# Attention and soft-tree kernel: the tree's transposes and what follows them a few slots later in the software pipeline

## The chip, the cores and the metric

The kernel runs on one core of a Trainium2 chip. The metric is the device time of one execution in microseconds (us). A core has a matrix engine (TensorE, in the profile PE, its weight loads apart as PEld), a vector engine (VectorE, DVE), an activation engine (ScalarE, ACT), a general one (GpSimd, POOL) and an engine that here only issues transfers (SyncE, SP). Each engine works off its own list of instructions in order; semaphores hold an instruction until another engine has done its part. An instruction that waits holds all that stand behind it on its engine.

## The reference

32 batches of 256 tokens of width 128, in float32, go through two sublayers, each between two layernorms and with a residual:

```python
x = x + _layernorm(attn(_layernorm(x), w_qkv, w_o))
x = x + _layernorm(ffn(_layernorm(x), Wq, routers, leaf_keys, leaf_values, Wout_w, Wout_b))

# attn: 16 heads of 8, causal
scores = jnp.einsum('bhsk,bhtk->bhst', Q, K) / sqrt(8)
probs = softmax(where(causal, scores, -inf))
out = jnp.einsum('bsd,md->bsm', concat(probs @ V), w_o)

# ffn: a soft binary tree of depth 8 over 256 leaves
gate = sigmoid((x @ Wq.T) @ routers.T)            # 255 inner nodes
for level in range(8):                            # product of branch probabilities
    lp = lp * [1 - g, g] of this level            # (tokens, 256)
ret = lp @ leaf_values
y = ret @ Wout_w.T + Wout_b
```

## The kernel before

One batch at a time is the unit of work, and 32 of them run through a software pipeline that is written out by hand. Time is counted in *slots*; a *step* is 12 slots (`SLOTS`, line 58), and one batch enters per step. A table of constants (lines 64 to 82) says in which slot after its start a batch does which part: an entry of 82 means slot 10 of the seventh step after the batch's own (82 = 6 x 12 + 10, steps counted from 0). For each engine one Python loop runs over the steps and their slots and writes, slot by slot, the parts that are due for any batch in flight. The table therefore sets nothing but the order of instructions on each engine; when they run is settled by semaphores. Within a slot the order is that of the code.

In one step at full load these parts of up to eight batches meet. By slot (of 12) on PE:

- attention scores twice, in ten of the twelve slots (none in 3 and 9): once to find each row's maximum (`smax`, two PSUM banks by turns; read by a DVE maximum, `mx`) and once for the exponent (`sexp`, two banks by turns; read by an ACT exp that writes `probs`). PE may write a bank again only when its reader of two slots ago is done (lines 985 and 992).
- `pvps`, the products with V, in slots 2, 5, 8 and 11.
- one *misc* job in most slots, which uses one of three PSUM banks: slot 0 the transposes of x1 (`J_X1T`, line 952), 3 the tree's gates Z (`J_Z`, 958), 4 the transposes of the attention output (`J_O`, 928), 5 the row maxima (`J_M`, 920), 6 the transposes of the normalised output `onorm` (`J_OT`, 936), 7 V, 8 the output projection y (`J_Y`, 945), 9 the transposes of xn (`J_XT`, 898), 11 the projection to q and k (`J_QK`, 906). Two more jobs follow the tree: `J_LPT`, the four transposes of the leaf probabilities `tree` and `right` (lines 962 to 967, wait on `tree_step`), and `J_RET`, four matmuls with the leaf values (lines 969 to 974). Before the change these stand in slots 10 and 2.

The tree is DVE's: eight levels, two a slot, in slots 5 to 8 (`T_TREE` = 77 to 80), each level two products, the last of which is `right`. DVE's other work by slot: slot 11 statistics of x1; slot 0 the remainder `rest` of q and k after their first bf16 part; slot 2 the third bf16 part (line 708), then a maximum, then the split of the row maxima (766 to 773); slot 3 the statistics of the next input; slot 4 `rden`, a maximum, `onorm` (780); slots 4 to 8 a maximum each between the tree's levels.

ACT has an exp in each of the ten score slots and otherwise copies PSUM out: slot 9 xT; 10 the two scalings `yn`; 11 q and k to their first bf16 part; 0 `oraw` and x1T; 1 the second bf16 part (line 520, waits on `rest_ready`; DVE's third part waits on it); 3 the tanh `u` of the gates; 4 to 8 `mrows`, `xn`, `oT`, V, y. After the tree it copies `lpT` (line 591, in `J_LPT`'s slot), takes the squares of `ret` and copies it (596 and 597, in `J_RET`'s slot), and scales it to `retn` (605, `T_LN4_NORM`).

POOL turns variances into `rstd` with a small add and a power, for four layernorms, adds the residuals (`x1`, line 428, slot 9; `outb`, line 442, `T_OUT`), all in its own order. SP issues the transfers: input load (slot 3), spill of the bf16 parts to DRAM (4), `mrows` (6), twelve loads that stack the parts into `qs` and `kd` (7), store of the result (`T_STORE`, line 368).

Buffers between the parts are rings of two (`tree`, `right`, `lpT`, `ret`, `retn`, `outb`, `u`), four (`x1`) or eight (`xin`).

Of the kernel before, what the change touches and what calls it, by code (L numbers as in the profile page):

```python
# [77 lines left out]
T_LN3_STATS = 71  # L78
J_X1T, J_Z = 72, 75
T_TREE = 77  # L80
J_LPT, J_RET = 82, 86
T_LN4_STATS, T_LN4_NORM, T_OUT, T_STORE = 86, 88, 88, 90

UNIT_SLOT = (0, 1, 2, 3, 4, 6, 7, 8, 9, 10)
MISC_JOBS = (J_XT, J_QK, J_V, J_M, J_O, J_OT, J_Y, J_X1T, J_Z, J_LPT, J_RET)
# [963 lines left out]
```

## Time and profile before

| | |
|---|---|
| median of 3 runs | 540.55 us (539.28 to 542.24) |
| the profiled execution | 539.7 us |
| its span (first to last instruction) | 537.9 us |
| busy share of the span | PE 87%, DVE 78%, ACT 81%, POOL 34% |
| instructions | 23649 |

The span has a filling part of some steps, a long middle in which a new batch enters every step and every engine repeats one pattern, and a drain. The shares are averages over all of it; the middle is read from one step, here the one from 294.59 to 309.35 us. Busy times of an engine may overlap a little from one instruction to the next, so the distance from start to start, not the duration, is what an instruction takes of its engine. A row's bracket tells how long the engine stood before it, and for whom.

### The profile page before, as it was taken

How to read it: one execution, taken by the hardware profiler on the slowest of the kernel's cores; microseconds unless marked ns; L12 is line 12 of the kernel's file. 1: busy time of each engine (PE TensorE's matmuls, PEld its weight loads, DVE VectorE, ACT ScalarE, POOL GpSimd, SP SyncE). 2: the span in 40 equal slices, each digit the busy share in tenths (PEclk: the TensorE clock that was granted, in tenths of full speed). 3: DMA queues.
4: the chain of work that ended last, by engine and by line, in shares of the span. 5: the costliest groups of instructions: out<-in, count | busy, mean ns of one | idle time of the engine just before them, and what ended most of it. 6: DMA issues, size and time to landing. Idle time of an engine off the chain costs nothing.

```text
span 537.9 us, 23649 instructions
## 1 busy us (share of the span) xinstructions
PE 468.9 (87%) x9075; PEld 326.4 (61%) x9075; DVE 417.4 (78%) x1468; ACT 436.1 (81%) x1226; POOL 180.9 (34%) x402
## 2 busy tenths in 40 slices
PE   3488888999999999999999999999999999989962
PEld 2355556666666666666666676666666666666641
DVE  2666778888898888888888988888888889877332
ACT  2324688889998888898899998988988999888852
POOL 7000022333333333333333333333333333223341
PEclk9656899999999999999999999999999999999975
DMA  2333333333333333333333333333333333220000
GB/s 78 98 99 101 113 99 96 99 101 104 100 100 102 101 112 111 97 99 101 101 104 100 98 102 102 111 113 101 94 102 103 103 96 94 89 73 14 13 10 20
DMA packets 59586, 49.11 MB, mean 91 GB/s; under 512 B 11090, under 2 KB 53330, under 8 KB 59474
## 3 DMA queue, kind: packets, MB, share of 16 engines
q1 hardware_dynamic: 58480, 47.14, 29.3%
q8 instruction: 72, 1.18, 0.9%
q10 hardware_dynamic: 994, 0.46, 0.3%
q14 instruction: 40, 0.33, 0.2%
HBM read 30.02 MB, written 16.78 MB: 87 GB/s over the span
## 4 chain that ended last, share of the span: by engine, by line
PE 51%; DVE 33%; issue 7%; ACT 3%; POOL 2%; SPq 2%; ACTq 1%; DMA 0%; POOLq 0%; DVEq 0%
PE misc L795 19%; PE smax L795 13%; PE pvps L795 7%; DVE mx L745 6%; DVE tree L686 5%; DVE mx L752 4%; DVE tree L682 4%; DVE mx L740 3%; PE sexp L795 3%; DVE mx L748 3%; PE misc L965 2%; PE misc L952 2%; PE misc L928 2%; DVE onorm L780 2%; DVE right L686 2%
## 5 line engine op out<-in xcount | busy, mean ns | idle before, releaser
L612 ACT ACTIVATE probs<-sexp 128x512 f32<-128x512 f32 x320 | 188.8, 594 | 3.7 <-PE sexp L795 3.0
L740 DVE TENSOR_REDUCE mx<-smax 128x2 f32<-128x512 f32 x128 | 87.8, 688 | 53.2 <-PE smax L795 53.0
L795 PE MATMUL smax<-kd,qs 48*64 48x256 bf16 (+3 forms) x2048 | 126.9, 235 | 0.0
L795 PE MATMUL sexp<-qs,kd 51*64 51x256 bf16 (+3 forms) x2048 | 123.7, 231 | 0.0
L795 PE MATMUL pvps<-probs,vaug 128*32 128x256 f32 (+3 forms) x2048 | 96.7, 307 | 0.0
L795 PE MATMUL smax<-mask,identb 64*64 64x256 bf16 (+1 forms) x640 | 89.3, 276 | 6.1 <-DMA qs<-spill 2.9
L402 POOL TENSOR_TENSOR rstd<-vare,neghalf 128x2 f32<-128x2 f32 x128 | 89.1, 696 | 10.0
L795 PEld LDWEIGHTS smax<-kd,qs 48*64 48x64 bf16 x2048 | 88.5, 110 | 0.5
L795 PE MATMUL sexp<-identb,mask 64*64 64x256 bf16 (+1 forms) x640 | 87.8, 271 | 0.0
L795 PEld LDWEIGHTS sexp<-qs,kd 51*64 51x64 bf16 x2048 | 86.3, 108 | 0.0
L745 DVE TENSOR_REDUCE mx<-smax 128x2 f32<-128x384 f32 x128 | 70.9, 554 | 11.4 <-PE smax L795 11.1
L795 PEld LDWEIGHTS smax<-mask,identb 64*64 64x64 bf16 x640 | 34.8, 105 | 52.0 <-issue 20.9
L795 PEld LDWEIGHTS pvps<-probs,vaug 128*32 128x32 f32 x2048 | 51.1, 109 | 23.1 <-issue 12.7
L399 POOL TENSOR_TENSOR vare<-msq,eps 128x2 f32<-128x2 f32 x64 | 12.8, 199 | 153.9 <-ACT square L483 153.9
L399 POOL TENSOR_TENSOR vare<-mv,eps 128x2 f32<-128x2 f32 x64 | 12.5, 195 | 148.5 <-DVE mv L666 148.5
L682 DVE SCALAR_TENSOR_TENSOR tree<-u,tree 128x4 f32<-128x4 f32 (+2 forms) x192 | 46.1, 240 | 3.7
L965 PE MATMUL misc<-ident,tree 128*128 128x128 f32 x64 | 17.0, 291 | 33.3 <-DVE right L686 33.3
L752 DVE TENSOR_REDUCE mx<-smax 128x4 f32<-128x512 f32 x64 | 43.9, 685 | 1.5 <-PE smax L795 1.5
L583 ACT ACTIVATE u<-misc,rstd 128x256 f32<-128x256 f32 x64 | 26.8, 470 | 19.4 <-PE misc L795 19.4
L795 PE MATMUL misc<-xT,wqk 128*128 128x256 f32 x128 | 39.8, 438 | 1.8 <-ACT xT L448 1.8
L686 DVE SCALAR_TENSOR_TENSOR tree<-u,tree 128x4 f32<-128x4 f32 (+2 forms) x192 | 38.8, 202 | 0.0
L483 ACT ACTIVATE square<-misc 128x128 f32<-128x128 f32 x128 | 33.6, 273 | 5.9 <-PE misc L795 5.8
(110 smaller groups left out, 1000.7 us busy)
## 6 DMA issues: line engine op xcount, KB each, us to landing
spill<-parts SPq DMA_DIRECT2D x32, 384.0 KB, 2.7
kd<-spill SPq DMA_DIRECT2D x64, 96.0 KB
qs<-spill SPq DMA_DIRECT2D x64, 96.0 KB
xin<-in_L_attn_x_dram SPq DMA_DIRECT2D x32, 128.0 KB, 2.6
kd<-spill SPq DMA_DIRECT2D x64, 64.0 KB
qs<-spill SPq DMA_DIRECT2D x64, 64.0 KB
out_dram<-outb SPq DMA_DIRECT2D x32, 128.0 KB, 1.9
kd<-spill SPq DMA_DIRECT2D x64, 32.0 KB
```

The costliest lines, as they stand in the source:

```text
L399: nc.gpsimd.tensor_tensor(vare[k][two][:, :], variance, eps[:, :], ALU.add).then_inc(step, 1)
L402: nc.gpsimd.tensor_tensor(rstd[k][two][:, :], vare[k][two][:, :], neghalf[:, :], ALU.pow).then_inc(step, 1)
L483: nc.scalar.activation(square[:, k // 2, b.two, t, :], src[:, 128 * t:128 * t + 128], ACT.Square, scale=float(D) ** -0.5, accum_out=msq[k] ...
L583: last = nc.scalar.activation(u[b.two][:, t, :], misc[slot % MISC_BANKS][:, GATES * t:GATES * t + GATES], ACT.Tanh, scale=rstd[2][b.two][: ...
L612: nc.scalar.activation(probs[b.two][:, n, :], sexp[n % 2][:, :], ACT.Exp, scale=float(DK) ** -0.5).then_inc(exp_done, 1)
L682: nc.vector.scalar_tensor_tensor(out=L[:, :, 2 * n:4 * n:2], in0=U[:, :, n - 1:2 * n - 1], scalar=1.0, in1=L[:, :, n:2 * n], op0=ALU.subtr ...
L686: nc.vector.scalar_tensor_tensor(out=dst, in0=U[:, :, n - 1:2 * n - 1], scalar=1.0, in1=L[:, :, n:2 * n], op0=ALU.add, op1=ALU.mult).then_ ...
L740: nc.vector.tensor_reduce(mx[b.two][:, first:first + 2, 3], S.rearrange("p (h t) -> p h t", h=2), AX_X, ALU.max).then_inc(max_done, 1)
L745: nc.vector.tensor_reduce(mx[b.two][:, first:first + 2, 2], S.rearrange("p (h t) -> p h t", h=2)[:, :, 0:192], AX_X, ALU.max)
L752: nc.vector.tensor_reduce(mx[b.two][:, first:first + 4, 1], S.rearrange("p (h t) -> p h t", h=4), AX_X, ALU.max).then_inc(max_done, 1)
L795: return nc.tensor.matmul(dst, lhsT, rhs, start=start, stop=stop, skip_group_check=True)
L965: nc.tensor.transpose(bank[:, 256 * t:256 * t + 128], tree[b.two][:, t, HALF:2 * HALF], ident[:, :])
```

## The change

Four parts of the second sublayer's end move to later slots of the table. The tree's transposes go from slot 82 to 85, which is slot 1 of a step, where there was no misc job. Ret goes from 86 to 94, which is slot 10 of a step, where the transposes were; its layernorm's statistics go with it, the scaling and the output add go from 88 to 96 (slot 4 to slot 0), the store from 90 to 98 (slot 6 to slot 2). Slot 2 has no misc job now. No instruction is added or taken out; `LAST` (line 86) becomes 8, so the loop over steps has 40 passes, not 39.

```diff
 T_TREE = 77
-J_LPT, J_RET = 82, 86
-T_LN4_STATS, T_LN4_NORM, T_OUT, T_STORE = 86, 88, 88, 90
+J_LPT, J_RET = 85, 94
+T_LN4_STATS, T_LN4_NORM, T_OUT, T_STORE = 94, 96, 96, 98
```

On PE, at the passage from slot 9 to slot 10 (a pvps group of slot 8, xn's transposes of slot 9, then slot 10, which ends here with the first scores; lva and lvb are the leaf values that ret multiplies with):

```order
 L795 MATMUL pvps<-probs,vaug 32x256 x4
 L898 MATMUL misc<-ident,xn 128x128 x2
-L965 MATMUL misc<-ident,tree 128x128
-L966 MATMUL misc<-ident,right 128x128
-L965 MATMUL misc<-ident,tree 128x128
-L966 MATMUL misc<-ident,right 128x128
+L795 MATMUL misc<-lva,lpT 128x128
+L795 MATMUL misc<-lvb,lpT 128x128
+L795 MATMUL misc<-lva,lpT 128x128
+L795 MATMUL misc<-lvb,lpT 128x128
 L795 MATMUL smax<-mask,identb 64x2x64 x2
 L795 MATMUL sexp<-identb,mask 64x2x64 x2
```

Slot 10 now begins with ret of the batch whose transposes were made nine slots ago, and the transposes stand three slots later, between the scores of slots 0 and 1.

On ACT, from slot 0's `oraw` copy to slot 4's exp, before (parts<-rest is the second bf16 part, probs<-sexp an exp):

```order
L448 ACTIVATE oraw<-pvps 128x512
L448 ACTIVATE x1T<-misc 128x256
L612 ACTIVATE probs<-sexp 128x512
L448 ACTIVATE parts<-rest 128x2x256
L612 ACTIVATE probs<-sexp 128x512
L483 ACTIVATE square,msq_1<-misc 128x128 x2
L448 ACTIVATE ret<-misc 128x256
L612 ACTIVATE probs<-sexp 128x512
L583 ACTIVATE u<-misc,rstd_0 128x256 x2
L489 ACTIVATE retn<-ret,rstd_1 128x128 x2
L612 ACTIVATE probs<-sexp 128x512
```

The same stretch after:

```order
L448 ACTIVATE oraw<-pvps 128x512
L448 ACTIVATE x1T<-misc 128x256
L489 ACTIVATE retn<-ret,rstd_1 128x128 x2
L612 ACTIVATE probs<-sexp 128x512
L448 ACTIVATE parts<-rest 128x2x256
L448 ACTIVATE lpT<-misc 128x512
L612 ACTIVATE probs<-sexp 128x512 x2
L583 ACTIVATE u<-misc,rstd_0 128x256 x2
L612 ACTIVATE probs<-sexp 128x512
```

`retn` has moved ahead of the exp of slot 0 and of the second bf16 part, lpT's copy has come in between that part and the next exp, and the squares and the copy of ret have gone to slot 10. On DVE the order of instructions is the same before and after.

## Rows read from the trace of the kernel before

**Rows 1.** One step by engine: stretch, length, busy us (instructions), granted clock, DMA:
```profile
294.59:309.35 14.76, 13.80 (x283) 9.60 (x284) 12.65 (x45) 13.39 (x39) 5.35 (x12) 1.00 0.34 102
```

**Rows 2.** The waits of the whole run: us in total, times, longest us:
```profile
PE misc L965 <- DVE right L686: 33.3, 30, 4.3
```

**Rows 3.** PE in that step: start us, us, instruction, [idle before <-releaser]:
```profile
294.59 0.30 PE L965 MATMUL misc<-ident,tree 128*128 128x128 f32 x1 [0.96 <-DVE right L686]
...
295.15 0.24 PE L795 MATMUL smax<-mask,identb 64*64 64x128 bf16 x2
...
297.80 0.44 PE L952 MATMUL misc<-ident,x 128*128 128x128 f32 x2
298.17 0.30 PE L795 MATMUL smax<-mask,identb 64*64 64x256 bf16 x2
...
298.98 0.49 PE L795 MATMUL misc<-lva,lpT 128*128 128x128 f32 x2
...
300.06 0.30 PE L795 MATMUL smax<-mask,identb 64*64 64x256 bf16 x2
...
304.37 0.44 PE L936 MATMUL misc<-ident,onorm 128*128 128x128 f32 x2
...
307.95 0.44 PE L898 MATMUL misc<-ident,xn 128*128 128x128 f32 x2
309.35 0.30 PE L965 MATMUL misc<-ident,tree 128*128 128x128 f32 x1 [0.97 <-DVE right L686]
```

**Rows 4.** DVE in the same step:
```profile
300.14 0.68 DVE L708 TENSOR_TENSOR parts<-rest,parts 128x512 bf16<-128x512 f32 x1
...
303.77 0.41 DVE L780 TENSOR_TENSOR onorm<-misc,rden 128x256 f32<-128x256 f32 x1
...
304.85 0.43 DVE L682 SCALAR_TENSOR_TENSOR tree<-u,tree 128x4 f32<-128x4 f32 x1
...
308.79 0.42 DVE L686 SCALAR_TENSOR_TENSOR right<-u,tree 128x256 f32<-128x256 f32 x1
```

**Rows 5.** ACT in the same step:
```profile
295.25 0.60 ACT L448 ACTIVATE lpT<-misc 128x512 f32<-128x512 f32 x1
295.75 0.59 ACT L612 ACTIVATE probs<-sexp 128x512 f32<-128x512 f32 x1
296.71 0.60 ACT L448 ACTIVATE parts<-misc 128x512 bf16<-128x512 f32 x1 [0.38 <-PE misc L795]
...
297.94 0.60 ACT L448 ACTIVATE oraw<-pvps 128x512 f32<-128x512 f32 x1
298.43 0.38 ACT L448 ACTIVATE x1T<-misc 128x256 f32<-128x256 f32 x1
298.78 0.60 ACT L612 ACTIVATE probs<-sexp 128x512 f32<-128x512 f32 x1
299.28 0.62 ACT L448 ACTIVATE parts<-rest 128x512 bf16<-128x512 f32 x1
...
300.27 0.28 ACT L483 ACTIVATE square<-misc 128x128 f32<-128x128 f32 x1
...
301.04 0.63 ACT L612 ACTIVATE probs<-sexp 128x512 f32<-128x512 f32 x1
...
302.99 0.69 ACT L489 ACTIVATE retn<-ret,rstd 128x128 f32<-128x128 f32 x2
303.57 0.59 ACT L612 ACTIVATE probs<-sexp 128x512 f32<-128x512 f32 x1
```

**Rows 6.** POOL in the same step:
```profile
301.25 0.69 POOL L402 TENSOR_TENSOR rstd<-vare,neghalf 128x2 f32<-128x2 f32 x1
...
304.54 0.73 POOL L442 TENSOR_TENSOR outb<-x,retn 128x256 f32<-128x256 f32 x1
...
309.94 0.72 POOL L428 TENSOR_TENSOR x<-xin,yn 128x256 f32<-128x256 f32 x1 [0.80 <-ACT yn L489]
```

**Rows 7.** The DMA queue of SP in the same step:
```profile
305.97 0.45 SPq L368 DMA_DIRECT2D out_dram<-outb  x1
```

## The prediction

> **What bounds the kernel now.** I read first the busy time of one step, from one batch's tree transposes to the next [rows 1]: 14.76 us, in which PE is busy for 13.80, ACT for 13.39, DVE for 12.65, POOL for 5.35, at the full granted clock of 1.00. No engine is full, three are nearly so, and whatever one of them waits for is soon late on the others. Second, the list of waits [rows 2]: PE stood 33.3 us in 30 waits for DVE's `right`, the tree's last product, longest 4.3; the others average (33.3 - 4.3)/29 = 1.0 us, about one per batch. Third, PE's timeline shows where [rows 3]: it ends xn's transposes (slot 9), which start at 307.95, and stands until 309.35. Fourth, DVE's timeline [rows 4]: from 300.14, where it starts the third bf16 part (slot 2), to the end of `right` at 308.79 + 0.42 = 309.21 it has no pause worth a mark; 0.14 later PE starts. So a step now is a loop of two engines: PE from the tree's transposes to the scores of slot 0, DVE from there to the end of the tree, PE again.
>
> **What the change removes.** The transposes move to slot 1 of the next step, five slots after `right`, so this wait goes. Two transposes in a row are passed on in 0.37 (297.80 to 298.17), so PE could have gone on at 307.95 + 0.37 = 308.32 and lost 309.35 - 308.32 = 1.03 us [rows 3]. On PE nothing else is added: the four transposes take 0.56 (294.59 to 295.15), the four ret matmuls 1.08 (298.98 to 300.06) [rows 3]; both only change places. If nothing else became late, a step would take 14.76 - 1.03 = 13.73.
>
> **What it makes late instead.** The order of DVE is the same. That of ACT is not, and there I expect most of the gain to go. Two moves count. Ret's matmuls now stand in slot 10, ahead of slot 0, in place of the shorter transposes. And the two `retn` scalings go from ACT's slot 4 to slot 0, ahead of the exp of slot 0 and of the copy that makes the second bf16 part (slot 1). DVE's third part waits for that copy, and behind it on DVE's queue stand a max, the split of the maxima, a layernorm's statistics, rden, another max and onorm, for which PE waits in slot 6.
>
> I take the start of x1's transposes (slot 0 on PE) as zero and go once round this loop.
>
> PE, from onorm's transposes (304.37) to the next zero (297.80 + 14.76 = 312.56): 8.19 before. Less the wait 1.03, less the tree's transposes 0.56, plus ret 1.08: 7.68 [rows 3].
>
> ACT, from zero: the oraw copy starts at 0.14 (297.94), x1T's copy 0.49 later (298.43), what follows it 0.35 later (298.78). Here stands `retn`, 0.58 (302.99 to 303.57). So the exp starts at 0.98 + 0.58 = 1.56, the copy of the second part 0.50 later (298.78 to 299.28) at 2.06, and ends 0.62 later at 2.68 [rows 5].
>
> DVE: before, its third part started at 300.14 - 297.80 = 2.34, and the copy had ended at 299.90 - 297.80 = 2.10: the copy was 0.24 early. Now it ends at 2.68 and DVE stands. What passes from ACT to DVE no row here shows at a tight place; DVE to PE took 0.14, so I bound it by 0 and 0.14 and take 0.05: 2.73. From there to onorm's end DVE needs 304.18 - 300.14 = 4.04, and 0.14 to PE: zero + 6.91 [rows 4]. Before it was 304.37 - 297.80 = 6.57 [rows 3].
>
> The step: 7.68 + 6.91 = 14.59, so 0.17 shorter than 14.76. The code gives 27 steps in which attention and tree both run at full load (7 to 33): 27 x 0.17 = 4.6 us. That is the main term. In the four steps after them the x1 chain of one batch at a time sets the pace, and ahead of Z on PE stand now 0.56 of transposes, not 1.08 of ret; that is worth at most 0.52 each, 2.1 in all, and nothing if the exp behind `retn` holds PE first. I take the half, 1.1.
>
> **The other moves, at nothing.** POOL: the rstd for `retn` moves behind the x1 add and ahead of the third layernorm's. The add ends at 310.66, 6.29 after onorm's transposes; 0.69 and a small add later, at about 7.3, rstd is there [rows 6]. `retn` wants it at 7.68 + 0.98 = 8.66, so 1.3 us cover it; without them every us is added to the step. The third layernorm's rstd is pushed by 1 us and not wanted before the tanh of slot 3. SP: the store leaves slot 6, so the 12 loads behind it start 0.45 sooner [rows 7], and comes in ahead of slot 3's load and slot 4's spill. It can issue when the output add is done, near 2.5 (below), and is through at 2.9; the spill wants the third part, 2.73 + 0.68 = 3.41 [rows 4], so the load's issue has 0.5 to itself. If that cover goes, the spill is late, but its bytes are wanted only in slot 7, behind the mrows transfers. The ring of four x1 buffers is rewritten 48 slots after a write, and x1 is now held for 27. The loop gets one more pass, which holds only the last batch's scalings and store, and these run when their inputs come.
>
> A place where engines meet in SBUF: DVE's first two-input product of the tree takes 0.43 and ends at 305.28, just as POOL's output add, 304.54 + 0.73 = 305.27, ends [rows 4, 6]; it stood behind the add. The Trainium skill, "SBUF — State Buffer", section "Who interferes with whom", says that a DVE instruction with two inputs in SBUF and a GpSimd instruction that reads SBUF exclude each other for a whole instruction, whichever starts first. By it this product gets shorter once the add leaves slot 4, and the third part (two SBUF inputs) is the one to fear for in the add's new place. The first is worth nothing in my sum, since it comes after onorm; the second is the last rival.
>
> **Sum.** 539.7 (the profiled execution) - 4.6 - 1.1 = 534.0. The median of the runs shown is 540.55, 0.85 above the profiled one; on that scale 534.9, so I say 535.
>
> **Rivals.** (a) The wait isn't taken up at DVE. Then the next one is the exp of slot 0 on ACT: started at 1.56, 0.59 long, 0.14 to PE, it lets slot 2's scores start at 2.29 (the buffers of exp scores are two), and PE needs 304.37 - 300.06 = 4.31 more to onorm's transposes [rows 3, 5]: 6.60 + 7.68 = 14.28, so 27 x 0.48 + 1.1 = 14.1 less, 526.5; without that one too, at 13.73, 28.9 less, 511.7. For it speaks that PE's is the only large wait; against it that DVE's order fixes the third part ahead of the rest. 12 in 100.
>
> (b) No change: ACT comes to oraw late. Between slots 9 and 0 it loses what slack it had: PE comes 1.03 - 0.52 = 0.51 sooner, and ret's squares and copy take 0.77 (300.27 to 301.04) where lpT's copy took 0.50 (295.25 to 295.75); the largest gap was 0.38 ahead of the qk copy [rows 5]. In all ACT had 14.76 - 13.39 = 1.37 idle [rows 1]. If oraw is late by 0.15, the step is 14.74 and only the drain is left: about 539. 20 in 100.
>
> (c) Slower: the output add on POOL runs into DVE's third part. `retn` ends at 0.98 + 0.69 = 1.67, so the add ends no sooner than 1.67 + 0.73 = 2.40 [rows 5, 6], and the third part starts at 2.73. From about 0.3 us of delay the part stands until the add's end; 0.55 us and more make the kernel slower than now. Its full price is the add's own 0.73: step 15.32, 27 x 0.56 - 1.1 = 14.0 more, 554.6; half of it, 27 x (0.36 - 0.17) - 1.1 = 4.0 more, 544.6. For it: POOL now has a further rstd ahead of the add. Against: by the times above POOL is free by then. 10 in 100.
>
> **How the numbers follow.** My forecast has 58 in 100, with 531 to 538.5 as its own range (0.12 us either way in each of 27 steps). The range 526 to 543 leaves out the far half of (a) and of (c). A change under 0.5%, 2.7 us, can't be told from none. Faster by more: nearly all of the forecast and (a), 0.66; same: most of (b) and the forecast's edge, 0.23; slower: (c) and a little of (b), 0.11.
>
> **What would show it.** Right: no wait for `right`; DVE idle ahead of the third part for ACT, near 0.4 a step; PE waiting for onorm in slot 6, near 0.3, and for the exp ahead of slot 2's scores, near 0.5; steps of 14.6; the tree's first two-input product well under 0.43. Wrong: steps under 14.3 (a), an oraw copy that follows ACT's own queue with PE long done (b), or a third part that ends with the output add and takes over 0.7 (c).

## The result and the profile after

| | before | after |
|---|---|---|
| median, us | 539.91 (538.53 to 542.24, 4 runs) | 524.38 (523.17 to 525.22, 4 runs) |
| ratio to before | | 0.9706 (95% interval 0.9666 to 0.9747) |
| profiled execution, its span | 539.7, 537.9 | 524.5, 522.6 |
| one step at full load | 14.76 | 14.31 |

The kernel became 15.5 us faster. I had said 535, so 5.5 us, with a range down to 526; the time lies below the range. The direction, the place and PE's waits were as forecast; DVE's wait for ACT was not seen as I had forecast it, and the size was off.

One step after, from onorm's transposes to the next (columns as in [rows 1]):

```profile
297.31:311.62 14.31, 13.96 (x283) 9.72 (x284) 12.48 (x47) 13.22 (x38) 5.37 (x13) 1.00 0.36 103
```

Three waits of the whole run after (us in total, times, longest us):

```profile
PEld sexp L795 <- ACT probs L612: 9.9, 29, 0.8
...
PE misc L936 <- DVE onorm L780: 8.1, 27, 1.0
...
PE misc L965 <- DVE right L686: 2.0, 1, 2.0
```

The wait for `right`, 33.3 us in 30 times before [rows 2], is left once, in the last step. What took its place is as forecast: PE waits for onorm (27 times, 0.3 each), and its weight loads for an exp (29 times).

PE after, one step, the lines that answer to [rows 3]:

```profile
286.56 0.44 PE L898 MATMUL misc<-ident,xn 128*128 128x128 f32 x2
286.83 0.39 PE L795 MATMUL misc<-lva,lpT 128*128 128x128 f32 x2
...
287.82 0.24 PE L795 MATMUL smax<-mask,identb 64*64 64x128 bf16 x2
...
290.47 0.44 PE L952 MATMUL misc<-ident,x 128*128 128x128 f32 x2
...
291.30 0.33 PE L965 MATMUL misc<-ident,tree 128*128 128x128 f32 x1
...
291.89 0.30 PE L795 MATMUL smax<-mask,identb 64*64 64x256 bf16 x2
...
292.29 0.30 PE L795 MATMUL smax<-mask,identb 64*64 64x256 bf16 x2
292.70 0.30 PE L795 MATMUL sexp<-identb,mask 64*64 64x256 bf16 x2
...
297.31 0.41 PE L936 MATMUL misc<-ident,onorm 128*128 128x128 f32 x2 [0.25 <-DVE onorm L780]
```

The tree's transposes (291.30) start without a wait. At 292.29 the maximum's scores of slot 2 start, those of the exp only at 292.70: the wait for the exp of slot 0, 0.41. At 297.31 is the wait for onorm, 0.25. All other rows follow each other.

DVE after, which answers to [rows 4]:

```profile
292.53 0.56 DVE L745 TENSOR_REDUCE mx<-smax 128x2 f32<-128x384 f32 x1 [0.29 <-PE smax L795]
293.00 0.28 DVE L748 TENSOR_REDUCE mx<-smax 128x2 f32<-128x128 f32 x1
293.20 0.69 DVE L708 TENSOR_TENSOR parts<-rest,parts 128x512 bf16<-128x512 f32 x1
...
296.76 0.41 DVE L780 TENSOR_TENSOR onorm<-misc,rden 128x256 f32<-128x256 f32 x1
...
297.82 0.15 DVE L682 SCALAR_TENSOR_TENSOR tree<-u,tree 128x4 f32<-128x4 f32 x1
```

ACT after, which answers to [rows 5]:

```profile
290.67 0.63 ACT L448 ACTIVATE oraw<-pvps 128x512 f32<-128x512 f32 x1
291.15 0.43 ACT L448 ACTIVATE x1T<-misc 128x256 f32<-128x256 f32 x1
291.42 0.74 ACT L489 ACTIVATE retn<-ret,rstd 128x128 f32<-128x128 f32 x2
292.00 0.64 ACT L612 ACTIVATE probs<-sexp 128x512 f32<-128x512 f32 x1
292.48 0.68 ACT L448 ACTIVATE parts<-rest 128x512 bf16<-128x512 f32 x1
```

POOL's output add after, which answers to [rows 6]:

```profile
292.23 0.72 POOL L442 TENSOR_TENSOR outb<-x,retn 128x256 f32<-128x256 f32 x1 [0.49 <-ACT retn L489]
```

With the start of x1's transposes (290.47) as zero: the second bf16 part is ready at 292.48 + 0.68 - 290.47 = 2.69 (forecast 2.68), the third starts at 2.73 (forecast 2.73), onorm's transposes at 6.84 (forecast 6.91). But the row of the third part bears no bracket: DVE did not stand ahead of it. The idle is one instruction earlier, 0.29 ahead of the maximum of slot 1, for PE's scores (292.53). That maximum is two reductions, passed on in 0.47 and 0.20, and it is through at 293.20. So there are two candidates for what holds the third part: ACT's copy (293.16), which I had named, and the maximum of slot 1, whose scores on PE now stand behind the tree's transposes, which I had not. They differ by 0.04 us, so the trace alone can't part them; the experiments can.

The rival (c) didn't happen. The output add ends at 292.23 + 0.72 = 292.95, 0.25 before the third part starts. The tree's first two-input product, now away from it, takes 0.15 where it took 0.43 [rows 4]: the Trainium skill's rule ("SBUF — State Buffer", section "Who interferes with whom") agrees with both traces.

### The profile page after: what moved, and what is told of

Same layout as the page of the kernel before. It is cut to its first block, busy times and chain, and to the rows that moved or that the text cites. A ratio compares the mean times of both kernels' runs of the same rounds, so it can differ in the third digit from the quotient of the medians.

```text
span 522.6 us, 23649 instructions
## 1 busy us (share of the span) xinstructions
PE 474.2 (91%) x9075; PEld 329.1 (63%) x9075; DVE 411.5 (79%) x1468; ACT 431.8 (83%) x1226; POOL 181.1 (35%) x402
## 4 chain that ended last, share of the span: by engine, by line
PE 54%; DVE 21%; issue 11%; ACT 8%; POOL 3%; SPq 1%; ACTq 1%; DMA 1%; DVEq 0%; POOLq 0%
PE misc L795 19%; PE smax L795 13%; PE pvps L795 8%; PE sexp L795 4%; DVE mx L752 4%; DVE mx L745 3%; PE misc L936 2%; PE misc L898 2%; PE misc L965 2%; DVE onorm L780 2%; PE misc L952 2%; POOL rstd L402 2%; ACT probs L612 2%; DVE stats L660 2%; DVE mv L666 1%
## 5 line engine op out<-in xcount | busy, mean ns | idle before, releaser
L795 PE MATMUL smax<-kd,qs 48*64 48x256 bf16 (+3 forms) x2048 | 129.4, 237 | 0.0
L795 PE MATMUL sexp<-qs,kd 51*64 51x256 bf16 (+3 forms) x2048 | 125.7, 232 | 0.0
L740 DVE TENSOR_REDUCE mx<-smax 128x2 f32<-128x512 f32 x128 | 86.4, 677 | 26.8 <-PE smax L795 26.6
L795 PEld LDWEIGHTS smax<-kd,qs 48*64 48x64 bf16 x2048 | 86.6, 110 | 0.5
L500 ACT ACTIVATE xn<-xin,nmr,rstd 128x128 f32<-128x128 f32 x64 | 28.1, 486 | 29.4 <-POOL nmr L409 29.4
L795 PEld LDWEIGHTS sexp<-identb,mask 64*64 64x64 bf16 x640 | 34.2, 104 | 11.1 <-ACT probs L612 9.9
L682 DVE SCALAR_TENSOR_TENSOR tree<-u,tree 128x4 f32<-128x4 f32 (+2 forms) x192 | 38.3, 199 | 3.7
L686 DVE SCALAR_TENSOR_TENSOR tree<-u,tree 128x4 f32<-128x4 f32 (+2 forms) x192 | 38.0, 198 | 0.0
L795 PE MATMUL misc<-wg,x1T 128*128 128x256 f32 x128 | 36.4, 407 | 0.3
```

The costliest lines, as they stand in the source:

```text
L500: nc.scalar.activation(xn[b.two][:, t, :], xin[b.eight][:, t, :], ACT.Identity, bias=nmr[b.two][:, t:t + 1], scale=rstd[0][b.two][:, t:t + ...
L682: nc.vector.scalar_tensor_tensor(out=L[:, :, 2 * n:4 * n:2], in0=U[:, :, n - 1:2 * n - 1], scalar=1.0, in1=L[:, :, n:2 * n], op0=ALU.subtr ...
L686: nc.vector.scalar_tensor_tensor(out=dst, in0=U[:, :, n - 1:2 * n - 1], scalar=1.0, in1=L[:, :, n:2 * n], op0=ALU.add, op1=ALU.mult).then_ ...
L740: nc.vector.tensor_reduce(mx[b.two][:, first:first + 2, 3], S.rearrange("p (h t) -> p h t", h=2), AX_X, ALU.max).then_inc(max_done, 1)
L795: return nc.tensor.matmul(dst, lhsT, rhs, start=start, stop=stop, skip_group_check=True)
```

## The experiments

Theory A is my prediction's: `retn`, exp, second part, third part, onorm. Theory B: the maximum of slot 1 holds the third part, behind the transposes. Theory C: both do, level with each other. All ratios stand against the kernel before as run on the same chip (median 539.91 for after, 540.63 for e1, e3, e4 and e5, 539.17 for e2, e5b, e6 and e8, 539.19 for e7 and e9). Steps are distances between starts of onorm's transposes near 260 us; e5's vary (below). The entries of the table in this order: tree's transposes, ret; ret's statistics, retn, output add, store.

| kernel | entries | median, us | ratio (95%) | step |
|---|---|---|---|---|
| before | 82, 86; 86, 88, 88, 90 | | 1 | 14.76 |
| after | 85, 94; 94, 96, 96, 98 | 524.38 | 0.9706 (0.9666 to 0.9747) | 14.31 |
| e1 | 85, 94; 94, 100, 100, 102 | 523.95 | 0.9699 (0.9663 to 0.9734) | 14.31 |
| e2 | 86, 94; 94, 96, 96, 98 | 524.01 | 0.9709 (0.9679 to 0.9738) | 14.31 |
| e3 | 86, 94; 94, 100, 100, 102 | 514.46 | 0.9517 (0.9487 to 0.9548) | 13.92 |
| e4 | 85, 98; 98, 100, 100, 102 | 532.02 | 0.9840 (0.9803 to 0.9878) | 14.38 |
| e5 | 94, 98; 98, 100, 100, 102 | 513.56 | 0.9500 (0.9470 to 0.9530) | 13.68 |
| e5b | 94, 98; 98, 100, 100, 110 | 511.30 | 0.9465 (0.9441 to 0.9489) | 13.68 |
| e8 | 85, 86; 86, 88, 88, 90 | 556.30 | 1.0301 (1.0258 to 1.0344) | 15.21 |
| e6 | after, retn twice | 541.03 | 1.0039 (1.0020 to 1.0058) | 14.89 |
| e7 | after, transposes twice | 536.64 | 0.9958 (0.9934 to 0.9981) | 14.74 |
| e9 | after, ret twice | 548.77 | 1.0189 (1.0150 to 1.0227) | 15.20 |

**Which of the two holds the third part.** e1 moves `retn` alone back to slot 4:

```diff
-T_LN4_STATS, T_LN4_NORM, T_OUT, T_STORE = 94, 96, 96, 98
+T_LN4_STATS, T_LN4_NORM, T_OUT, T_STORE = 94, 100, 100, 102
```

> Against the changed kernel (524.4 us, a step of 14.31 from onorm's transposes to the next) only the scaling retn goes back to slot 4 (table entry 100), with the output add and the store behind it; tree transposes stay at 85, ret at 94. Theory A, the loop of my prediction (retn, exp of slot 0, second bf16 part, DVE's third part, onorm, PE): the second part ends 0.57 earlier, the third part is free, PE's wait of 0.25 for onorm and its wait of 0.41 for the exp go; step about 14.05, time about 517. Theory B (the third part is held by DVE's maximum of slot 1, whose scores now stand behind the tree's transposes on PE; in the trace of the changed kernel the maximum is through at 293.20, the second part at 293.16, the third part starts at 293.20): the third part stays where it is, step 14.3, time 523 to 525.

Measured: 523.95, a step of 14.31, the same as after. Theory A alone has fallen. e2 moves the transposes alone out of the way of slot 1's scores, and e3 does both:

```diff
-J_LPT, J_RET = 85, 94
+J_LPT, J_RET = 86, 94
```

> The changed kernel with one number altered: the tree's transposes in slot 2 (86) instead of slot 1, so that slot 1's scores come 0.59 us sooner; retn stays in slot 0. e1_retn_back showed that moving retn alone away is worth nothing. Theory B alone (only the maximum of slot 1 holds DVE's third part): the step falls as in e3_retn_back_lpT_slot2, to 13.9, time 514 to 516. Theory C (two holders, level to 0.04 us: the maximum of slot 1 at 2.73 after the x1 transposes, and the second bf16 part behind retn at 2.69 + 0.03): the second part holds it as before, step 14.25 to 14.3, time 522 to 525; only both moves together help.

> As e1_retn_back, and the tree's transposes go from slot 1 to slot 2 (86), so that the scores of slot 1 come 0.59 us sooner. Theory A gives what e1 gives, about 517. Theory B, with both holders of the third part out of the way: step 13.8 to 14.05, time 510 to 517, and clearly below e1.

e2 gave 524.01 and 14.31, no change; so B alone has fallen too. Its DVE shows the holder that is left:

```profile
276.75 0.28 DVE L748 TENSOR_REDUCE mx<-smax 128x2 f32<-128x128 f32 x1
277.33 0.69 DVE L708 TENSOR_TENSOR parts<-rest,parts 128x512 bf16<-128x512 f32 x1 [0.30 <-ACT parts L448]
```

The maximum of slot 1 is through at 276.75 + 0.20, and DVE stands 0.30 for ACT's copy, which in ACT's timeline is:

```profile
276.61 0.69 ACT L448 ACTIVATE parts<-rest 128x512 bf16<-128x512 f32 x1
```

It ends at 277.30, and 0.03 later the third part starts (I had bounded this passage by 0 and 0.14). e3, with both holders out of the way, gave 514.46: 9.5 us that neither move brings alone. Its step of 13.92 is a new loop; from the chain of waits of e3 (start us, us, what):

```profile
271.02 0.30 DVE mx L745
...
271.77 0.46 DVE mx L745
...
275.90 0.42 DVE onorm L780
276.32 0.14 issue
276.46 0.41 PE misc L936 x2
```

The chain passes from PE to DVE at the maximum of slot 0 (271.02), which waits for slot 0's scores, and from there DVE works without a stop through the maximum of slot 1 (271.77) to onorm, for which PE waits still. So the loop of e3 is PE from onorm's transposes to slot 0's scores, and DVE's own queue from there to onorm.

The same from the other side, by doubling. e6 does `retn` twice (the first pair into a spare buffer), e7 the transposes, e9 the matmuls of ret. The edit of e6, without its indents and without the line that allocates the buffer:

```diff
+for t in range(2):
+    nc.scalar.activation(spare[b.two][:, t, :], ret[b.two][:, t, :], ACT.Copy,
+                         scale=rstd[3][b.two][:, t:t + 1])
 scale_rows(3, b, retn[b.two], ret[b.two], retn_ready)
```

> The changed kernel with the two retn scalings of slot 0 done twice (the first pair goes to a spare buffer that nothing reads). ACT needs 0.58 us more ahead of the exp of slot 0. Theory C: the second part ends 0.58 later and now holds the third part alone, step 14.31 + 0.55 = 14.85, time about 539. Theory B alone: the exp of slot 0 gets later and PE waits longer for it in slot 2, but the third part not; step at most 14.5, time under 530.

> The changed kernel with the tree's four transposes in slot 1 done twice into the same bank: PE's scores of slot 1 come 0.44 us later (four at 0.11). Theory C: DVE's maximum of slot 1 then holds the third part alone, step 14.31 + 0.44 = 14.75, time about 536. If PE's wait of 0.41 for the exp of slot 0 takes the addition in and the maximum of slot 1 is not a holder: step 14.3 to 14.4, 524 to 527.

> The changed kernel with ret's matmuls of slot 10 done twice (the first pass is overwritten). By the loop, the stretch from onorm's transposes to x1's transposes is PE's own and holds no wait, so the step grows by the whole addition: by 0.9, the four at the pitch of 0.22 in the changed kernel's trace, to 15.2, time about 548. If PE had hidden slack there (ACT's xT copy or its queue up to oraw late on their own): by less than 0.5, under 538.

All three came out by C's numbers: steps of 14.89 (14.85 forecast), 14.74 (14.75) and 15.20 (15.2), times of 541.0, 536.6 and 548.8. In e6 DVE shows it at once:

```profile
286.28 0.69 DVE L712 TENSOR_TENSOR parts<-rest,parts 128x512 bf16<-128x512 f32 x1 [0.49 <-ACT parts L449]
```

Removing either holder is worth nothing, adding to either costs in full. Two levelled holders look like that, and in the trace of after alone only one of them has a mark. e9 shows that the stretch from onorm's to x1's transposes is PE's without slack.

**The wait alone.** e5 keeps each part in its slot of before and takes it one step later, so no engine's order within a step changes; e5b also has the store away from the stacking loads (entry 110, not 102). The edit of e5 against before:

```diff
-J_LPT, J_RET = 82, 86
-T_LN4_STATS, T_LN4_NORM, T_OUT, T_STORE = 86, 88, 88, 90
+J_LPT, J_RET = 94, 98
+T_LN4_STATS, T_LN4_NORM, T_OUT, T_STORE = 98, 100, 100, 102
```

> The kernel before with the tree's transposes, ret, retn, output add and store each exactly 12 slots later (94, 98, 100, 100, 102): the order of instructions within a step is that of the kernel before on every engine, only the batch they work on is one older, so the wait for right goes and nothing else moves. If the wait's own length is the whole matter: 14.76 - 1.1 = 13.65 a step, time 510. If ACT's queue takes over, since it had only 0.93 of pauses between xn and oraw: 13.9 to 14.1, 514 to 520. If the wait comes back elsewhere in full, 14.7, 538.

> e5_one_step_later (513.6) with the store at 110 (slot 2) instead of 102 (slot 6), so that on SP it no longer stands ahead of the twelve stacking loads. In e5 PE is without other waits in most steps (13.68) but its weight loads waited 22 times, 10.0 us in all, for the last of those loads. If the store's 0.45 us ahead of them is why: the waits shrink and the time falls by 2 to 5 us, to 509 to 512. If the loads are late for the spill's or mrows' sake: 513.5, no change.

e5 gave 513.56, with PE free of waits in the step shown:

```profile
266.88 0.44 PE L898 MATMUL misc<-ident,xn 128*128 128x128 f32 x2
267.16 0.27 PE L965 MATMUL misc<-ident,tree 128*128 128x128 f32 x1
...
276.98 0.44 PE L936 MATMUL misc<-ident,onorm 128*128 128x128 f32 x2
```

No row has a bracket; from the onorm transposes of one step (263.30) to those of the next it is 13.68, and 14.76 - 13.68 = 1.08 us a step: the wait's whole length, which ACT's queue does not take back. Not every step of e5 is that short: in its middle they go from 13.61 to 14.14. e5b's there are 13.66 to 13.74 but for one near the end, and the waits of PE's weight loads for the stacked `qs` fell from 22 (10.0 us) to 7 (5.2 us), as expected. Its 511.30 is 2.3 less than e5's time, but on another chip, where before itself was 1.5 faster, and the intervals of the two ratios overlap; that the time fell is therefore not shown. It is the lowest time here, with PE busy for 13.64 of a step's 13.68 (columns as in [rows 1]):

```profile
261.46:275.14 13.68, 13.64 (x289) 9.62 (x283) 12.62 (x46) 12.98 (x39) 5.37 (x12) 1.00 0.38 110
```

**The transposes without ret.** e4 leaves ret in slot 2 as before, one step later, and what follows ret likewise; e8 leaves ret and all behind it where they were (entries 85, 86; 86, 88, 88, 90). The edit of e4 against before:

```diff
-J_LPT, J_RET = 82, 86
-T_LN4_STATS, T_LN4_NORM, T_OUT, T_STORE = 86, 88, 88, 90
+J_LPT, J_RET = 85, 98
+T_LN4_STATS, T_LN4_NORM, T_OUT, T_STORE = 98, 100, 100, 102
```

> Tree transposes at 85 as in the changed kernel, but ret at 98, retn and output add at 100, store at 102: in a step they stand in slots 2, 4 and 6, where the kernel before had them, so only the transposes and lpT's copy have another place in a step than before. Theory A: onorm's transposes to the next x1 transposes lose ret (about 0.99), the second part is early, and PE alone bounds the step: about 13.7, 508. Theory B: the third part comes 2.73 after the x1 transposes as in the changed kernel, but PE now has ret between them and onorm, 6.57 + 0.59 = 7.16, so PE is later than DVE all the same: 13.8, 510. Both say faster than the changed kernel; if ACT's queue is the bound (13.4 busy a step), 14.1, 519.

> The kernel before with only the tree's transposes moved (82 to 85); ret, retn, add and store stay at 86, 88, 88, 90. The wait for right goes as in the changed kernel, but ret now comes one slot after its transposes and has to wait for lpT's copy on ACT, which stands behind the second bf16 part: by e4_ret_in_slot2's rows transposes through at 1.4 after the x1 transposes, lpT copied at 2.5, ret no sooner than 2.6, so PE stands about 0.8 in slot 2; onorm's transposes at 7.5 after the x1 transposes, and 6.6 from there to the next: 14.1. With ACT's loop as in e4 (tanh, retn, exps, xT, qk) 14.4 to 14.6. Time 519 to 534, so slower than e5_one_step_later and perhaps than the changed kernel.

Both were misses. e4 gave 532.02, slower than after, where I had said 508 to 519. Its PE:

```profile
271.16 0.44 PE L898 MATMUL misc<-ident,xn 128*128 128x128 f32 x2
271.53 0.24 PE L795 MATMUL smax<-mask,identb 64*64 64x128 bf16 x2
...
272.45 1.10 PE L795 MATMUL misc<-xT,wqk 128*128 128x256 f32 x4 [0.45 <-ACT xT L448]
...
276.56 0.49 PE L795 MATMUL misc<-lva,lpT 128*128 128x128 f32 x2
...
277.65 0.30 PE L795 MATMUL smax<-mask,identb 64*64 64x256 bf16 x2
```

With nothing between xn's transposes (slot 9) and slot 10's scores, PE reaches the qk matmuls 0.45 before ACT has copied xT; the wait list has 30 of these, 13.9 us. ACT is in one chain there, from the tanh of slot 3 through `retn`, the exps and xn to xT (265.47 to 272.31, with no wait marked on it). In before and e5 the tree's transposes stood in this gap, in after ret: misc work in slot 10 is a cover for ACT's copy. The step (14.38) is near after's 14.31, which makes 1.9 us. Of the 5.6 us between the spans (528.2 and 522.6) 4.0 lie behind the last transposes of onorm: ret of the batch before last stands there behind the last tree's transposes on PE, so that the last ret starts 3.78 after them and not 1.86, and from the last x1 transposes to the last tree's it is 8.43, not 6.21.

e8 gave 556.30, slower than before, where I had said 519 to 534. Its PE:

```profile
268.37 1.10 PE L795 MATMUL misc<-xT,wqk 128*128 128x256 f32 x4 [0.47 <-ACT xT L448]
...
273.33 0.46 PE L795 MATMUL misc<-lva,lpT 128*128 128x128 f32 x2 [0.78 <-ACT lpT L448]
```

Ret waits 0.78 for lpT's copy, as expected (0.8), and qk waits 0.47 for xT. What I missed is that both lie in series on one chain, which passes from ACT (xT) to PE, back to ACT (lpT), to PE's ret and Z, and through ACT's tanh to the next xT, so the step is 15.21. Moving the transposes without ret costs 3%.

## Why the prediction was wrong

- *The wait goes, and with it 1.03 us a step of PE.* Right; 1.08 by e5.
- *Most of it is lost again at onorm, over `retn` and the second part.* The place was right, and 1.08 - 0.45 = 0.63 us a step of it is lost (I had said 1.03 - 0.17 = 0.86). The time at which the third part starts, 2.73, came out to the digit, but that is in part luck: the maximum that I had left out ends within 0.04 us of the copy that I had counted. That `retn` is why was half right: e2 and e6 show it as a holder, e1 shows that the tree's transposes, which I had priced at PE's time only, hold the same instruction over slot 1's scores. I walked ACT's queue to the third part and not DVE's own.
- *PE from onorm's to x1's transposes: 7.68.* This is the step that failed. It measured 290.47 + 14.31 - 297.31 = 7.47. I had taken the pair of xn's transposes at 0.37 and ret at 1.08, both from places between bf16 scores; together 1.45. Next to each other they took 287.82 - 286.56 = 1.26. In e4, where scores stand around both, they took 0.37 and 1.09 again. So 0.19 of the 0.21 comes from setting two pieces of like work (float32, tiles of 128 by 128) side by side. The scores around them otherwise differ in type and in tile, and the trace of before has a row in which the tile alone differs:

```profile
295.35 0.27 PE L795 MATMUL sexp<-qs,kd 51*64 51x256 bf16 x2
295.55 1.13 PE L795 MATMUL misc<-xT,wqk 128*128 128x256 f32 x4
...
302.68 0.27 PE L795 MATMUL sexp<-qs,kd 51*64 51x256 bf16 x2
302.79 0.27 PE L795 MATMUL sexp<-qs,kd 51*64 51x256 bf16 x2
302.99 0.26 PE L920 MATMUL misc<-identb,mparts 128*96 128x128 bf16 x1
```

A group of scores passes on to another like it in 0.11 (302.68 to 302.79), to float32 in 128 by 128 tiles in 0.20 (295.35 to 295.55), and to bf16 in 128 by 96 tiles in 0.20 too (302.79 to 302.99). So the price needs no change of type; whether a change of type alone has one, no run here shows.
- *DVE and the passage to onorm: 6.91.* It measured 6.84, from the third part to onorm's end 3.97, not 4.04. With the row above the step is 7.47 + 6.84 = 14.31, not 14.59: 27 x 0.28 = 7.6 us of the 10.6 missed (535 - 524.4).
- *The drain, 1.1.* Too small: of the span's 15.3 us, 27 x (14.76 - 14.31) = 12.2 are the full steps and 3.1 the rest. The up to 0.52 in each of four steps did not come: from the first to the last of the last four x1 transposes it is 520.10 - 487.75 = 32.35 before and 506.94 - 473.87 = 33.07 after. Most of the 3.1 lies in the last step. PE before, at its end:

```profile
520.10 0.66 PE L952 MATMUL misc<-ident,x 128*128 128x128 f32 x2 [1.46 <-POOL x L428]
520.55 0.63 PE L795 MATMUL misc<-lva,lpT 128*128 128x128 f32 x2
...
522.26 1.91 PE L795 MATMUL misc<-wg,x1T 128*128 128x256 f32 x4
528.44 0.45 PE L965 MATMUL misc<-ident,tree 128*128 128x128 f32 x1 [4.27 <-DVE right L686]
```

The same place after:

```profile
506.94 0.41 PE L952 MATMUL misc<-ident,x 128*128 128x128 f32 x2 [2.63 <-POOL x L428]
507.18 0.27 PE L965 MATMUL misc<-ident,tree 128*128 128x128 f32 x1
...
507.91 1.38 PE L795 MATMUL misc<-wg,x1T 128*128 128x256 f32 x4
...
513.15 0.45 PE L965 MATMUL misc<-ident,tree 128*128 128x128 f32 x1 [2.03 <-DVE right L686]
```

From x1's transposes to the tree's: 8.34 before, 6.21 after, 2.1 less. Ret of the batch before is out of Z's way, which I had seen and priced by rows of the middle at 0.52; here its four matmuls took 1.71 before (520.55 to 522.26), where after the tree's transposes take 0.73 (507.18 to 507.91). And Z took 1.38, not 1.91. In both differences PE's clock has a part (Z's own stretch, first before, then after; the eighth column is the granted clock, whose levels 0.50 and 1.00 are 1.2 and 2.4 GHz; 0.79 is a stretch in which it fell):

```profile
522.26:524.17 1.91, 1.91 (x5) 1.00 (x4) 0.00 (x0) 0.90 (x5) 0.88 (x2) 0.50 0.00 0
```

```profile
507.91:509.09 1.18, 1.18 (x5) 0.69 (x5) 0.00 (x0) 1.02 (x3) 1.13 (x2) 0.79 0.00 0
```

Why the clock fell ahead of the last x1 transposes in before and behind them in after isn't settled by these runs, so this part of the gain is luck.
- *Rivals.* (a) has nearly the measured step, 14.28, and its time, 526.5, but not its mechanism: the loop over the third part did form, and e1, which takes `retn` out of the way of the exp of slot 0, left the step at 14.31. (b), ACT late at oraw, did not: oraw came 0.20 after zero, 0.06 later than I took.
- *POOL, SP, x1's ring at nothing.* Right for the sum, and no wait for SP or the ring appeared in the step. Two waits for POOL did: DVE's statistics of x1 stood 0.32 for the x1 add and ACT's xn 0.69 for POOL's part of its layernorm. Both fell into slack: DVE stood 0.21 for slot 0's scores afterwards, and PE read oT, behind xn on ACT, without a wait.

## What to carry to other kernels

Here a wait of an in-order engine was removed in full, and with only some loads of `qs` late in its place, by giving the waiting instruction older data in the same place of the loop (e5), while each change of place moved load on to other queues; e3 shows that a change of place can come as close (514.46 against 513.56), but only with every holder out of the way. Walk each queue that leads to the next late instruction, its own engine's too: two holders that are level hide each other, and then neither removal pays while both together do. And price a moved piece by the neighbours it will have, not by those it had.

## What the runs showed of the hardware

A float32 matmul group on PE in 128 by 128 tiles cost less next to another such group than between score groups in smaller tiles: 1.26 us for xn's transposes and ret side by side (after), 0.37 + 1.09 apart (e4). The change of tile had this price also between two bf16 groups, 0.20 where like groups passed on in 0.11 (before). A DVE instruction with two SBUF inputs stood behind POOL's residual add until that ended (0.43 in before; 0.53 in e1, with the add back in slot 4), and took 0.15 away from it (after). ACT handed over to DVE in 0.03 us (e2), DVE to PE in 0.14 (before, after and e3).
